# Relative attention's last slots: SP's stores ahead of a read, and half of the last batch's stores on ScalarE

## The chip, the cores and the metric

The kernel runs on one core of a Trainium2 chip. The metric is the device time of one execution in microseconds (us). The profile is of one execution on the same core, with times counted from the start of its span.

## What is computed

Two layers of a gated network over 64 batches of 128 tokens with 128 features. Each layer is a cross attention to 77 context tokens and then a mixture of experts, each added to `x` behind a gate. The change lies in the second layer's attention, which adds learned values for the relative position of query and key:

```python
scores = jnp.einsum('bhqd,bhkd->bhqk', q, k)
rel_k = rel_key_table[ids]                       # ids: clip(q - k) for each query and key
scores = scores + jnp.einsum('bhqd,qkd->bhqk', q, rel_k)
attn = jax.nn.softmax(scores / sqrt(hd), axis=-1)
out = jnp.einsum('bhqk,bhkd->bhqd', attn, v)
out = out + jnp.einsum('bhqk,qkd->bhqd', attn, rel_value_table[ids])   # the relative values
x = x + jnp.tanh(g_xattn[1]) * (out @ Wo + bo)
```

After it come the layer norm of the new `x` and the second mixture of experts.

## The kernel before, in words

`relative_attention` is one block in which each of the five engines runs its own program, written as slots: slot n works on batch n and on its neighbours, from slot -4 to slot 67. Slots 4 to 59 are a hardware loop of two slots a turn, the others are written out. The engines meet through semaphores alone. `p` is the parity of a batch, `o` the other one, and most buffers exist once for each.

The relative values take a way of their own. TensorE multiplies the probabilities with the value table, four groups a batch (`relative`, L1595), ScalarE copies each group to `rel_all` (`copy_relative`, L1739, semaphore `rel_copied`). What is wanted of it are the blocks of one query each, which lie on a diagonal, so it goes through DRAM: SP issues eight stores a batch, one for each query position `c` within a group (`write_relative`, L1510, 8 KB each in rows of 32 bytes, in two halves of four), and then one read of 64 KB back into `rel` (`read_relative`, L1516), which waits on `r_out` until all eight stores of its batch have landed. GpSimd adds `rel` to the mixed values (`add_relative`, L1799) and divides by the row sums (`divide`, L1806). TensorE turns the result (`fin_turn`, L1632), ScalarE and VectorE take its high and low parts (L1753, L1906), TensorE multiplies by the output weights (`fin_project`, L1642 and L1643), VectorE adds to `x_all` (`residual`, L1927) and takes statistics (L1933).

The turned values and the product share one PSUM bank (`fin_ps`), so `fin_turn` of batch n also waits on `x_ready` for the residual of batch n - 1.

In slot n, SP does `read_relative(n - 2)`, then the first half of `write_relative(n - 1)`, `read_queries(n + 2)`, the second half, and `write_queries(n + 3)`. In slot 64 the calls for queries are empty, since there is no such batch: what is left is the read of batch 62 and the eight stores of batch 63. In slot 65 it is the read of batch 63. SP executes in this order, so a waiting DMA holds those behind it.

The block ends when all engines are done. The layer norm's constants (L95 to L120), the router (`r1`) and the experts (`f1`) follow in blocks of their own.

Of the kernel before, what the change touches and what calls it, by code (L numbers as in the profile page):

```python
# [13 lines left out]
P = 128  # L14
# [3 lines left out]
HD = D // NH  # L18
# [6 lines left out]
QC = 8  # L25
# [28 lines left out]
def wait(eng, sem, value):  # L54

    if isinstance(value, int) and value <= 0:
        return
    eng.wait_ge(sem, value)  # L58


def inside(n, lo, hi):

    return lo <= n < hi if isinstance(n, int) else True


def slots(eng, first, lo, hi, last, body):

    for n in range(first, lo):
        body(n, n % 2)
    if hi > lo:  # L70
        with eng.Fori(0, (hi - lo) // 2) as i:
            for r in range(2):
                body(2 * i + (lo + r), (lo + r) % 2)
    for n in range(max(lo, hi), last):
        body(n, n % 2)
# [1330 lines left out]
def relative_attention(nc, B, io, x_all, stats, mean, rstd, xn_shift, ident, gates, ctx_t, tables, attention):  # L1406
# [6 lines left out]
    with ExitStack() as ctx:  # L1413
        def sb(n, s, d=F32):
            return ctx.enter_context(nc.sbuf_tensor("a1_" + n, s, d))
# [7 lines left out]
        def sem(n):  # L1423
            return ctx.enter_context(nc.semaphore("a1_" + n))
# [17 lines left out]
        rel_all = [sb(f"rel_all{p}", [P, QG, QC * HD]) for p in range(2)]  # L1442
# [22 lines left out]
        r_written = [t.rearrange("(g c) (h d) -> c h g d", c=QC, d=HD) for t in r_dram]  # L1465
# [3 lines left out]
        q_out, q_in, r_out, r_in = ([sem(f"{n}{p}") for p in range(2)] for n in ("q_out", "q_in", "r_out", "r_in"))  # L1469
# [6 lines left out]
        rel_ready, rel_copied = sem("rel_ready"), sem("rel_copied")  # L1476
# [8 lines left out]
        def products(a, b):  # L1485

            return [(a[0], b[0]), (a[0], b[1]), (a[1], b[0])]

        with nc.Block(name="a1") as block:
            @block.sync  # L1490
            def _(sp):
                sp.wait_ge(attention.emptied, 32)

                def write_queries(n, p):
                    if inside(n, 0, B):
                        sp.wait_ge(rows_low, n + 1)
                        sp.dma_start(q_written[p], q_parts[p][:, :, :].rearrange("q a (d h) -> q (a d) h", d=HD)
                                     ).then_inc(q_out[p], 16)

                def read_queries(n, p):  # L1500
                    if inside(n, 0, B):
                        sp.wait_ge(q_out[p], (n - p) * 8 + 16)
                        wait(sp, score_ready, 4 * n - 4)
                        sp.dma_start(q_pos[p][:, :, :], q_read[p]).then_inc(q_in[p], 16)

                def write_relative(n, p, half):
                    if inside(n, 0, B):
                        sp.wait_ge(rel_copied, 4 * n + 4)
                        for c in range(QC // 2 * half, QC // 2 * (half + 1)):
                            sp.dma_start(r_written[p][c], rel_all[p][c:P:QC, :, HD * c:HD * (c + 1)]  # L1510
                                         ).then_inc(r_out[p], 16)

                def read_relative(n, p):
                    if inside(n, 0, B):
                        sp.wait_ge(r_out[p], (n - p) * QC * 8 + QC * 16)
                        sp.dma_start(rel[p][:, :, :].rearrange("q h d -> q (h d)"), r_dram[p]).then_inc(r_in[p], 16)  # L1516

                def slot(n, p):
                    o = 1 - p
                    read_relative(n - 2, p)  # L1520
                    write_relative(n - 1, o, 0)
                    read_queries(n + 2, p)
                    write_relative(n - 1, o, 1)
                    write_queries(n + 3, o)

                slots(sp, FIRST, LO, HI, LAST, slot)

            @block.tensor
# [148 lines left out]
            def _(act):  # L1677
                act.wait_ge(attention.loaded, 16 * len(attention.loads))

                def high_output():  # L1680
                    act.wait_ge(weights_ready, 1)
                    nc.scalar.activation(w_out[0][:, :], w_o[:, :], ACT.Copy).then_inc(w_out_high, 1)
# [7 lines left out]
                def high_parts(n, p):  # L1690
                    o = 1 - p
                    if inside(n, -2, B):
                        act.wait_ge(proj_ready, n + 3)
                        if inside(n + 1, 0, B):
                            wait(act, score_ready, 4 * n)
                            last = nc.scalar.activation(k_t[o][0][:, :], prep_ps[:, K_COLS], ACT.Identity,
                                                        bias=b_k[:, 0:1])
                        if inside(n, 0, B):
                            wait(act, mix_ready, n - 1)
                            last = nc.scalar.activation(value[p][:, :, 0:HD],  # L1700
                                                        prep_ps[0:KC, V_COLS].rearrange("k (h d) -> k h d", d=HD),
                                                        ACT.Copy)
                        if inside(n + 2, 0, B):
                            wait(act, q_out[p], (n + 2 - p) * 8)
                            nc.scalar.activation(q_parts[p][:, 0, :], prep_ps[:, ROW_COLS], ACT.Copy)
                            wait(act, q_head_ready, 2 * n + 2)
                            last = nc.scalar.activation(q_t[p][0][:, :], prep_ps[:, Q_COLS], ACT.Identity,
                                                        bias=b_q[:, 0:1])
                        last.then_inc(proj_high, 1)
# [7 lines left out]
                def exp(n, u):  # L1717
                    if inside(n, 0, B):
                        act.wait_ge(shifted, 4 * n + u + 1)
                        nc.scalar.activation(prob[u][:, :, :], prob[u][:, :, :], ACT.Exp, scale=SCALE).then_inc(exped, 1)  # L1720

                def high_prob(n, p, u):
                    if inside(n, 0, B):
                        act.wait_ge(prob_ready, 4 * n + u + 1)
                        wait(act, rel_ready, 4 * n + u - 7)
                        wait(act, mix_ready, n - 1)
                        nc.scalar.activation(prob_t[p][0][:, 4 * u:4 * u + 4, :],  # L1727
                                             trans_ps[u % 2][0:KC, :].rearrange("k (g r) -> k g r", g=4),
                                             ACT.Copy).then_inc(prob_high, 1)

                def copy_relative(n, p, u):
                    if inside(n, 0, B):
                        act.wait_ge(rel_ready, 4 * n + u + 1)
                        if u == 0:
                            wait(act, r_out[p], (n - p) * QC * 8)
                            wait(act, r_in[p], (n - p) * 8)
                        if u == 3:
                            wait(act, mixed_ready, n - 1)
                        nc.scalar.activation(rel_all[p][:, 4 * u:4 * u + 4, :].rearrange("r g w -> r (g w)"),  # L1739
                                             rel_ps[:, 0:4 * QC * HD], ACT.Copy).then_inc(rel_copied, 1)  # L1740

                def copy_rows(n):
                    if inside(n, 0, B):
                        act.wait_ge(mix_ready, n + 1)
                        wait(act, rows_turned, n)
                        nc.scalar.activation(mixed_rows[:, :, :].rearrange("r u q -> r (u q)"), rows_ps[:, :],
                                             ACT.Copy).then_inc(rows_copied, 1)
# [7 lines left out]
                def slot(n, p):  # L1755
                    o = 1 - p
                    if isinstance(n, int) and n == -2:
                        high_output()
                    high_prob(n - 1, o, 2)
                    exp(n, 0)  # L1760
                    high_prob(n - 1, o, 3)
                    copy_relative(n - 1, o, 1)
                    exp(n, 1)
                    high_parts(n, p)
                    copy_relative(n - 1, o, 2)
                    high_prob(n, p, 0)
                    high_mixed(n - 3, o)
                    exp(n, 2)
                    high_prob(n, p, 1)
                    copy_relative(n - 1, o, 3)  # L1770
                    copy_rows(n - 1)
                    exp(n, 3)
                    normalize(n + 4, p)
                    copy_xn(n + 3, o)
                    copy_relative(n, p, 0)
# [319 lines left out]
```

## Time and profile before

| | |
|---|---|
| median of 3 runs | 2180.55 us (2179.08 to 2180.61) |
| the profiled execution's own time | 2174.02 us |
| its span, first to last instruction | 2172.1 us |
| granted TensorE clock over the span | 0.972 |
| TensorE busy over the span | 94% |
| second attention's last slots (62 to 67) | about 1745 to 1774.5 us of the span |
| second router and expert scores | about 1774.5 to 1821.7 us |

A line of the timeline gives the start in us, the duration, the engine, the line of the kernel, what is written and read, and in brackets how long the engine had been idle and what ended that. "SPq" and "ACTq" are the DMA commands that SP and ScalarE issue; the duration is that of issuing, not of the transfer.

### The profile page before, as it was taken

How to read it: one execution, taken by the hardware profiler on the slowest of the kernel's cores; microseconds unless marked ns; L12 is line 12 of the kernel's file. 1: busy time of each engine (PE TensorE's matmuls, PEld its weight loads, DVE VectorE, ACT ScalarE, POOL GpSimd, SP SyncE). 2: the span in 40 equal slices, each digit the busy share in tenths (PEclk: the TensorE clock that was granted, in tenths of full speed). 3: DMA queues.
4: the chain of work that ended last, by engine and by line, in shares of the span. 5: the costliest groups of instructions: out<-in, count | busy, mean ns of one | idle time of the engine just before them, and what ended most of it. 6: DMA issues, size and time to landing. Idle time of an engine off the chain costs nothing. (4 is left out here: it accounts for less than half of the span.)

```text
span 2172.1 us, 82958 instructions
## 1 busy us (share of the span) xinstructions
PE 2031.3 (94%) x28380; PEld 1567.1 (72%) x28380; DVE 1903.7 (88%) x4323; ACT 1573.5 (72%) x3516; POOL 1571.2 (72%) x1456
## 2 busy tenths in 40 slices
PE   3899999976999999999999799999999967999999
PEld 2788888863666666666665689999999944666666
DVE  5799999987888888988988789999999968888888
ACT  3788888876555655556555578888888756888887
POOL 1577676743666666666666799999999933888887
PEclk9899999988999999999999899999999977999999
DMA  5100000002422223222220355555555520000000
GB/s 166 28 6 6 6 6 7 6 3 64 111 85 86 78 82 87 82 79 89 79 77 29 63 81 90 83 90 83 90 83 90 83 59 1 15 10 14 10 14 15
DMA packets 476443, 121.41 MB, mean 56 GB/s; under 512 B 431879, under 2 KB 446855, under 8 KB 475604
## 3 DMA queue, kind: packets, MB, share of 16 engines
q1 hardware_dynamic: 476084, 120.41, 25.1%
q8 instruction: 42, 0.69, 0.1%
q14 instruction: 29, 0.24, 0.0%
q10 hardware_dynamic: 288, 0.07, 0.0%
HBM read 106.51 MB, written 13.89 MB: 55 GB/s over the span
## 5 line engine op out<-in xcount | busy, mean ns | idle before, releaser
L1242 POOL TENSOR_TENSOR f_low<-f_hidden,f_high 128x512 f16<-128x512 f32 x336 | 442.2, 1321 | 217.3 <-ACT f_high L1174 215.4
L1200 DVE TENSOR_TENSOR f_hidden<-f_hidden,f_share 128x512 f32<-128x512 f32 x336 | 374.2, 1114 | 0.0
L1389 POOL TENSOR_TENSOR f_low<-f_hidden,f_high 128x512 f16<-128x512 f32 x256 | 296.4, 1159 | 74.3 <-ACT f_high L1332 74.3
L1180 ACT ACTIVATE f_act_out<-f_gate 128x512 f32<-128x512 f32 x336 | 200.3, 596 | 192.8 <-PE f_gate L1144 192.8
L1223 DVE SCALAR_TENSOR_TENSOR f_hidden<-f_up,f_act_out 128x512 f32<-128x512 f32 x336 | 229.6, 683 | 82.6 <-PE f_up L1144 50.7
L1174 ACT ACTIVATE f_high<-f_hidden 128x512 f16<-128x512 f32 x336 | 210.5, 627 | 72.8 <-DVE f_hidden L1200 71.6
L1154 PE MATMUL f_y<-w_high,f_high 128*128 128x128 f16 x1344 | 242.4, 219 | 2.2 <-POOL f_low L1242 2.2
L1790 POOL TENSOR_TENSOR a_q_head_high<-a_q_t_high,a_head_mask 128x2048 f16<-128x2048 f16 x64 | 233.0, 3640 | 14.9 <-DVE a_value L1877 7.4
L1154 PE MATMUL f_y<-w_low,f_high 128*128 128x128 f16 x1344 | 242.4, 219 | 0.0
L1154 PE MATMUL f_y<-w_high,f_low 128*128 128x128 f16 x1344 | 242.4, 219 | 0.0
L1790 POOL TENSOR_TENSOR a_q_head_low<-a_q_t_low,a_head_mask 128x2048 f16<-128x2048 f16 x64 | 233.1, 3642 | 0.0
L1375 DVE SCALAR_TENSOR_TENSOR f_hidden<-f_in,f_act_out 128x512 f32<-128x512 f32 x256 | 175.4, 685 | 49.9 <-ACT f_act_out L1339 49.9
L1339 ACT ACTIVATE f_act_out<-f_in 128x512 f32<-128x512 f32 x256 | 152.9, 597 | 65.5 <-PE f_in L1301 60.0
L1573 PE MATMUL a_score<-a_k_t_high,a_q_head_high 128*128 128x77 f16 x1024 | 186.5, 201 | 3.1 <-DMA a_q_pos<-queries 2.9
L1313 PE MATMUL f_y<-w_high,f_high 128*128 128x128 f16 x1024 | 184.8, 219 | 2.2 <-DVE x_all L1353 0.6
L1575 PE MATMUL a_score<-table_low,a_q_pos 128*128 128x77 f16 x1024 | 186.7, 202 | 0.0
L1575 PE MATMUL a_score<-table_high,a_q_pos 128*128 128x77 f16 x1024 | 186.7, 202 | 0.0
L1573 PE MATMUL a_score<-a_k_t_high,a_q_head_low 128*128 128x77 f16 x1024 | 186.5, 201 | 0.0
L1573 PE MATMUL a_score<-a_k_t_low,a_q_head_high 128*128 128x77 f16 x1024 | 186.3, 201 | 0.0
L1313 PE MATMUL f_y<-w_high,f_low 128*128 128x128 f16 x1024 | 184.6, 219 | 0.0
L1313 PE MATMUL f_y<-w_low,f_high 128*128 128x128 f16 x1024 | 184.6, 219 | 0.0
L1900 DVE TENSOR_TENSOR a_prob_t_low<-a_trans,a_prob_t_high 77x512 f16<-77x512 f32 x256 | 166.4, 670 | 10.9 <-ACT a_prob_t_high L1727 10.5
(279 smaller groups left out, 8165.8 us busy)
## 6 DMA issues: line engine op xcount, KB each, us to landing
f_share<-expert_shares SPq DMA_DIRECT2D x128, 256.0 KB, 3.2
a_q_pos<-queries SPq DMA_DIRECT2D x64, 512.0 KB
f_share<-expert_shares SPq DMA_DIRECT2D x128, 128.0 KB, 3.0
relative_values<-a_rel_all SPq DMA_DIRECT2D x512, 8.0 KB
x_all<-in_x SPq DMA_DIRECT2D x4, 1024.0 KB, 8.0
f_share<-expert_shares SPq DMA_DIRECT2D x128, 32.0 KB, 1.8
queries<-a_q_parts SPq DMA_DIRECT2D x64, 64.0 KB, 3.2
a_rel<-relative_values SPq DMA_DIRECT2D x64, 64.0 KB, 2.1
```

Of the source, the lines that this page charges most:

```text
L1154: mm = nc.tensor.matmul(dst, h[r][:, own], w_down[part][:, m, :], start=(m == 0 and t == 0 and k == 0), stop=(m == M - 1 and k == 2), skip ...
L1174: nc.scalar.activation(high[r][:, :], hidden[r][:, :], ACT.Copy).then_inc(high_ready, 1)
L1180: nc.scalar.activation(act_out[m % RING][:, :], gate_ps[m % BANKS][:, :], ACT.Silu, scale=1.0 / WSCALE).then_inc(act_ready, 1)
L1200: nc.vector.tensor_tensor(hidden[r][:, :], hidden[r][:, :], share[k][:, :, :].rearrange("p t q -> p (t q)"), ALU.mult).then_inc(scaled, 1)
L1223: nc.vector.scalar_tensor_tensor(out=hidden[r][:, :], in0=up_ps[m % BANKS][:, :], scalar=1.0 / WSCALE, in1=act_out[r][:, :], op0=ALU.mult, ...
L1242: nc.gpsimd.tensor_tensor(low[r][:, :], hidden[r][:, :], high[r][:, :], ALU.subtract).then_inc(low_ready, 1)
L1313: mm = nc.tensor.matmul(dst, h[m % RING][:, own], w_down[part][:, m, :], start=(c == 0 and t == 0 and k == 0), stop=(c == per - 1 and k == 2),
L1375: nc.vector.scalar_tensor_tensor(out=dst, in0=src, scalar=scalar, in1=a, op0=op, op1=ALU.mult).then_inc(hidden_ready, 1)
L1389: nc.gpsimd.tensor_tensor(low[k][:, :], hidden[k][:, :], high[k][:, :], ALU.subtract).then_inc(low_ready, 1)
L1573: nc.tensor.matmul(dst, q[:, QC * g:QC * (g + 1), :], t[:, :], start=(k == 0), stop=False)
L1575: mm = nc.tensor.matmul(dst, q_pos[p][:, g, :], key_table[k][:, 0, window], start=False, stop=(k == 1))
L1790: nc.gpsimd.tensor_tensor(q_head[p][k][:, :, :], q_t[p][k][:, :].unsqueeze(2).broadcast_to([P, P, NH]), head_mask[:, :].unsqueeze(1).broad ...
```

## The change

Two edits, both for slots of the unrolled end. `late(n)` holds for slots 64 and on: there SP's `read_relative(n - 2)` stands behind the stores of batch n - 1. `by_scalar(n)` holds for batch 63 alone: the second half of its stores is left out of SP's program, and ScalarE issues them, behind `copy_rows(63)` in slot 64.

```diff
+        def late(n):
+            return isinstance(n, int) and n >= B
+        def by_scalar(n):
+            return isinstance(n, int) and n == B - 1
...
                 def write_relative(n, p, half):
-                    if inside(n, 0, B):
+                    if inside(n, 0, B) and not (half == 1 and by_scalar(n)):
                         sp.wait_ge(rel_copied, 4 * n + 4)
                         for c in range(QC // 2 * half, QC // 2 * (half + 1)):
                             sp.dma_start(r_written[p][c], rel_all[p][c:P:QC, :, HD * c:HD * (c + 1)]
...
                 def slot(n, p):
                     o = 1 - p
-                    read_relative(n - 2, p)
+                    if not late(n):
+                        read_relative(n - 2, p)
                     write_relative(n - 1, o, 0)
                     read_queries(n + 2, p)
                     write_relative(n - 1, o, 1)
+                    if late(n):
+                        read_relative(n - 2, p)
                     write_queries(n + 3, o)
...
+                def write_relative(n, p):
+                    if inside(n, 0, B) and by_scalar(n):
+                        act.wait_ge(rel_copied, 4 * n + 4)
+                        for c in range(QC // 2, QC):
+                            act.dma_start(r_written[p][c], rel_all[p][c:P:QC, :, HD * c:HD * (c + 1)]
+                                          ).then_inc(r_out[p], 16)
...
                     copy_rows(n - 1)
+                    write_relative(n - 1, o)
                     exp(n, 3)
```

In the order of SP's instructions, the end of the attention block reads like this before, from the read of batch 61 (slot 63) on; the stores are L1510, the reads L1516:

```order
L1516 DMA a_rel<-relative_values 128x128 [waits a1_r_out1]
L1510 DMA relative_values<-a_rel_all 16x16x8 [waits a1_rel_copied]
L1510 DMA relative_values<-a_rel_all 16x16x8 x3
L1510 DMA relative_values<-a_rel_all 16x16x8 [waits a1_rel_copied]
L1510 DMA relative_values<-a_rel_all 16x16x8 x3
L1516 DMA a_rel<-relative_values 128x128 [waits a1_r_out0]
L1510 DMA relative_values<-a_rel_all 16x16x8 [waits a1_rel_copied]
L1510 DMA relative_values<-a_rel_all 16x16x8 x3
L1510 DMA relative_values<-a_rel_all 16x16x8 [waits a1_rel_copied]
L1510 DMA relative_values<-a_rel_all 16x16x8 x3
L1516 DMA a_rel<-relative_values 128x128 [waits a1_r_out1]
```

And this is the same place of SP's program in the changed kernel, where lines have moved by eight:

```order
L1524 DMA a_rel<-relative_values 128x128 [waits a1_r_out1]
L1518 DMA relative_values<-a_rel_all 16x16x8 [waits a1_rel_copied]
L1518 DMA relative_values<-a_rel_all 16x16x8 x3
L1518 DMA relative_values<-a_rel_all 16x16x8 [waits a1_rel_copied]
L1518 DMA relative_values<-a_rel_all 16x16x8 x3
L1518 DMA relative_values<-a_rel_all 16x16x8 [waits a1_rel_copied]
L1518 DMA relative_values<-a_rel_all 16x16x8 x3
L1524 DMA a_rel<-relative_values 128x128 [waits a1_r_out0]
L1524 DMA a_rel<-relative_values 128x128 [waits a1_r_out1]
```

Batch 62's read has moved from ahead of batch 63's stores to behind them, and four of these eight stores are gone from SP.

On ScalarE the four stand here in the changed kernel, in slot 64, between the copy of batch 63's mixed rows and the high parts of batches 62 and 63:

```order
L1771 ACTIVATE a_mixed_t_high<-a_mix 128x128 [waits a1_y_ready,a1_mixed_turned]
L1750 ACTIVATE a_rel_all<-a_rel 128x256 [waits a1_mixed_ready,a1_rel_ready]
L1764 ACTIVATE a_mixed_rows<-a_rows 128x512 [waits a1_rows_turned,a1_mix_ready]
L1757 DMA relative_values<-a_rel_all 16x16x8 [waits a1_rel_copied]
L1757 DMA relative_values<-a_rel_all 16x16x8 x3
L1771 ACTIVATE a_mixed_t_high<-a_mix 128x128 [waits a1_y_ready,a1_mixed_turned] x2
```

All of ScalarE's other instructions keep their order. The loop's slots are the same in both kernels.

## Rows read from the trace of the kernel before

**Rows 1.** The page: TensorE in 40 slices of the span, and the chain that ended last

```profile
PE   3899999976999999999999799999999967999999
...
PE 16%; issue 0%; DVE 0%; ACT 0%; POOL 0%; DVEq 0%
```

**Rows 2.** Who waited for whom, 1744 to 1775 us: us in total, times, longest

```profile
POOL a_mixed L1799 <- DMA a_rel<-relative_values: 25.5, 4, 7.3
...
SPq L1516 <- DMA relative_values<-a_rel_all: 6.9, 4, 2.1
```

**Rows 3.** Timeline of SP, 1744 to 1775 us: reads (L1516) and stores (L1510)

```profile
1745.39 0.34 SPq L1516 DMA_DIRECT2D a_rel<-relative_values  x1
1745.78 5.72 SPq L1510 DMA_DIRECT2D relative_values<-a_rel_all  x8
1752.84 0.34 SPq L1516 DMA_DIRECT2D a_rel<-relative_values  x1
1754.78 5.11 SPq L1510 DMA_DIRECT2D relative_values<-a_rel_all  x8
1762.06 0.33 SPq L1516 DMA_DIRECT2D a_rel<-relative_values  x1
1762.43 5.10 SPq L1510 DMA_DIRECT2D relative_values<-a_rel_all  x8
1768.86 0.33 SPq L1516 DMA_DIRECT2D a_rel<-relative_values  x1
```

**Rows 4.** Timeline of GpSimd (POOL), the adding of the values read, batches 60 to 63

```profile
1748.49 0.45 POOL L1799 TENSOR_TENSOR a_mixed<-a_mixed,a_rel 128x128 f32<-128x128 f32 x1 [6.01 <-DMA a_rel<-relative_values]
...
1763.82 0.45 POOL L1799 TENSOR_TENSOR a_mixed<-a_mixed,a_rel 128x128 f32<-128x128 f32 x1 [7.29 <-DMA a_rel<-relative_values]
...
1770.84 0.45 POOL L1799 TENSOR_TENSOR a_mixed<-a_mixed,a_rel 128x128 f32<-128x128 f32 x1 [6.09 <-DMA a_rel<-relative_values]
```

**Rows 5.** Timeline of ScalarE, 1754 to 1775 us

```profile
1754.37 0.38 ACT L1739 ACTIVATE a_rel_all<-a_rel 128x256 f32<-128x256 f32 x1 [0.35 <-PE a_rel L1595]
...
1759.89 0.38 ACT L1739 ACTIVATE a_rel_all<-a_rel 128x256 f32<-128x256 f32 x1 [0.74 <-PE a_rel L1595]
1760.17 0.59 ACT L1746 ACTIVATE a_mixed_rows<-a_rows 128x512 f32<-128x512 f32 x1
1765.32 0.28 ACT L1753 ACTIVATE a_mixed_t_high<-a_mix 128x128 f16<-128x128 f32 x1 [4.55 <-PE a_mix L1632]
```

**Rows 6.** Timelines of TensorE and VectorE: the last two batches' turn and residual

```profile
1771.83 0.48 PE L1632 MATMUL a_mix<-ident,a_mixed 128*128 128x128 f32 x1 [5.25 <-POOL a_mixed L1806]
```

```profile
1765.63 0.29 DVE L1906 TENSOR_TENSOR a_mixed_t_low<-a_mix,a_mixed_t_high 128x128 f16<-128x128 f32 x1 [2.93 <-ACT a_mixed_t_high L1753]
1766.62 0.29 DVE L1927 TENSOR_TENSOR x_all<-x_all,a_mix 128x128 f32<-128x128 f32 x1 [0.70 <-PE a_mix L1643]
...
1774.57 0.27 DVE L100 TENSOR_TENSOR ln_diff<-stats 128x64 f32<-128x64 f32 x1 [0.31 <-PEq L1489]
```

**Rows 7.** Issue of stores elsewhere: SP's timeline near 1736 us, and all 512

```profile
1736.47 2.50 SPq L1510 DMA_DIRECT2D relative_values<-a_rel_all  x4
```

```profile
L1510 SPq DMA_DIRECT2D relative_values<-a_rel_all x512: 532/610/2061, 1227.7 to 1766.9; - x171
```

**Rows 8.** A DMA command of ScalarE's at the kernel's start

```profile
1.17 0.45 ACTq L1986 DMA_DIRECT2D gates<-in_gates  x1
```

**Rows 9.** Stretches: us, then each engine's busy time, granted clock, DMA share, GB/s

```profile
1762.43:1767.53 5.10, 1.08 (x5) 0.53 (x5) 1.15 (x4) 0.28 (x1) 0.86 (x2) 0.50 0.19 23
...
1784.00:1794.00 10.00, 6.10 (x44) 3.09 (x36) 9.04 (x30) 9.07 (x24) 5.87 (x8) 1.00 0.04 16
1794.00:1800.00 6.00, 4.39 (x18) 2.06 (x19) 5.18 (x18) 4.63 (x15) 1.35 (x2) 0.50 0.00 0
```

**Rows 10.** The chain that ended last, its first pieces: the second experts

```profile
1821.71 0.04 issue
...
1822.34 0.43 PE f_in L1300
```

## Prediction, written before the changed kernel ran

> **What bounds the kernel now.** I read the page first. TensorE is busy nearly throughout, the dips in the 40 slices are few, and one lies near the 33rd slice, around 1740 to 1790 us, where the second attention ends and the second router begins. The chain that ended last covers only the last 16% of the span [rows 1]: it begins at 1821.71, with the first products of the second experts [rows 10]. It says nothing on the attention's end, so that had to be read from waits and timelines. The stages are blocks with a meeting of all engines between them, so a microsecond taken off the last batch of the attention should come off the whole, unless the next stage gives it back.
>
> The waits between 1744 and 1775 us name the limit there: GpSimd waits 25.5 us in four waits for the relative values to come back from DRAM, up to 7.3 us each. SP itself waits 6.9 us in four waits for stores to land [rows 2]. SP's timeline shows the cause. For batch 63 it issues eight stores from 1762.43 for 5.10 us, to 1767.53; the last lands so that the read goes out at 1768.86 [rows 3]; the add starts at 1770.84 [rows 4] and `fin_turn` at 1771.83; the next stage's first instruction starts at 1774.57 [rows 6]. Batch 63's stores could have gone at 1759.89 + 0.38 = 1760.27, when ScalarE had its last copy [rows 5], but SP stood in front of the read of batch 62, which went out at 1762.06 because the stores of 62, issued until 1759.89, were not down before [rows 3].
>
> **The change, part by part.** *The stores ahead of the read.* After the last copy of batch 62 (1754.37 + 0.38 = 1754.75) SP's first store began at 1754.78, 0.03 us later [rows 3, 5]. So batch 63's begin at 1760.30 in place of 1762.43: 2.13 us earlier. Four of them take 2.50 us where nothing is in their way [rows 7], so SP is done at 1762.80.
>
> *Half of the stores on ScalarE.* A DMA command of its at the start took 0.45 us [rows 8], for another shape; SP's stores take 0.61 us in the median of 512 and 2.06 at the most [rows 7]. Neither row shows this store on this queue. I bound it by 0.45 and 2.06 us and take SP's 0.61, the same command in the same shape. ScalarE is free from 1760.27, or from 1760.17 + 0.59 = 1760.76 if the DMA stands behind the copy of rows [rows 5], and the last of four is issued between 1762.8 and 1763.3; I take 1763.0. Behind it on ScalarE stands the high part of batch 62, at 1765.32 before [rows 5], so this hides in 4.55 us of idle time. It costs something only if the four stores take over 5 us. There were eight in a row on SP (5.10 us), now there are four and four side by side (2.5 us).
>
> *Batch 63, call it chain A.* From the last store's issue to the read SP took 1.34 us (1751.50 to 1752.84), 2.17 (1759.89 to 1762.06) and 1.33 (1767.53 to 1768.86) in batches 61 to 63 [rows 3]. I take 1.75, between them, since this landing has two queues behind it; the read goes out at 1763.0 + 1.75 = 1764.75. From read to add it was 3.10, 1.76 and 1.98 us in batches 60, 62 and 63 [rows 3, 4]; I take 1.98, and from add to `fin_turn` 1771.83 - 1770.84 = 0.99 us [rows 4, 6]. That gives `fin_turn` of batch 63 at 1767.7. The bounds: 1762.8 + 1.33 + 1.76 + 0.99 = 1766.9, and 1763.3 + 2.17 + 3.10 + 0.99 = 1769.6.
>
> *Batch 62, chain B.* Its read is late now: it goes out behind SP's four stores, at 1762.80 + 0.04 = 1762.84 (the step from a command to the next in rows 3), 0.78 us after 1762.06. Everything of batch 62 moves by that: its residual from 1766.62 + 0.29 = 1766.91 to 1767.69 [rows 6]. This matters, since `fin_turn` of batch 63 waits for that residual too. With 0.03 us from engine to engine, as from 1765.32 + 0.28 to 1765.63 [rows 5, 6], it can't be before 1767.7.
>
> *The sum.* The later of the two chains decides: 1767.7 by either. Against 1771.83 that is 4.1 us, and this is close to a ceiling, because chain B has no faster step in any row. When two chains with spread of their own stand level, their maximum is later than either; chain A reaches to 1769.6 on its own. I take 0.3 us off for it: 3.8 us. The profiled execution then has a span of 2168.3 us and an own time of 2174.02 - 3.8 = 2170.2 us. It lies 6.53 us below the median of the runs before, and I carry the difference over: 2180.55 - 3.8 = 2176.75 us, or 0.17% less.
>
> *What is moved and costs nothing.* The loop's slots are unchanged. Nobody but GpSimd waits for batch 62's read, and its add had stood idle for 7.29 us [rows 4]. DMA capacity: while SP issues its eight stores the 16 DMA engines are busy for 0.19 of the time [rows 9]; twice the rate asks for about 0.4.
>
> **The Trainium skill.** "DMA: Bandwidth & Descriptors", section "Issuing engines are not separate DMA queues", says that DMAs begun by different engines run on the same 16 DMA engines and interleave, and that starting them on several engines saves only the sequencer's time to issue, usually small beside the transfer. By this rule the second edit is worth little; by the rows issuing is 5.10 us of the 6.43 from the first store to the read, so here it is the large part.
>
> **The rivals.**
>
> *The two queues share what sets the pace (chance 0.17).* If eight stores take 5.10 us however they are split, they are all out at 1760.30 + 5.10 = 1765.40, and SP, at half pace, comes to the read of batch 62 then: 3.34 us late in place of 0.78. Its residual ends at 1766.91 + 3.34 = 1770.25, and `fin_turn` of 63 starts at 1770.3: a gain of 1.5 us, 2179.0 us. For it: stores reach 2.06 us where the queue is full [rows 7]. Against it: the DMA engines are at 0.19 [rows 9]. [...]
>
> *Nothing comes through (0.06).* The next stage could wait for something that doesn't move. Its weights are fetched only inside its own block, so I see no such thing; 2180.5 us.
>
> *More than the sum (0.10).* The clock granted in the router falls from 1.00 in 1784 to 1794 us to 0.50 in 1794 to 1800 us [rows 9]. It is at 2.4 GHz in the first and at 1.2 in the second, after a stretch in which TensorE was busy for 6.10 of 10 us. The second expert product took 0.43 us in the chain, at 1822.34 [rows 10]. When the block begins 4 us earlier the falls may lie elsewhere: at 4.39 us of matmuls in the 6 us at the low clock, up to about 2.2 us are in play, in either direction. 2174.6 us at the good end.
>
> *Slower (0.07).* ScalarE's stores are slow, by one mechanism: a cost of issue on its queue for these rows of 32 bytes. At 1.81 us each, the last is issued when SP's last was before (1760.3 + 4 x 1.81 = 1767.54), and the gain is gone; at 2.06 us it ends at 1768.54, 1.0 us late, and the time is 2181.6 us. The high parts of batch 62, queued behind on ScalarE, would then be late as well. To be slower by over 0.2% it takes 2.9 us a store (1760.3 + 11.6 = 1771.9, 4.4 us late): 2184.9 us.
>
> **How the numbers follow.** The forecast, 3 to 4.4 us of gain, has the remaining 0.60. About 0.2% (4.36 us) is what a measurement of this kernel can tell from no change. The forecast lies just under it: of its 0.60 some 0.22 fall above, with the run's own scatter (the three runs spread by 1.5 us) and the clock; with the 0.10 of the larger gain that is 0.32 for faster. Same is the rest, 0.38 + 0.17 + 0.06 = 0.61, and slower 0.07. The range reaches from the good end of the clock, 2174.8, to 2179.8, which takes in the shared pace with scatter and leaves out the case of nothing, the slower one and a little at the fast end, 0.17 in all.
>
> **What would show it.** In the changed kernel's trace: four stores by ScalarE's queue from 1760.3 to 1760.8 us on, side by side with four of SP's, each at about 0.6 us; the read of batch 62 at about 1762.8 and that of batch 63 at about 1764.8, 4.1 us earlier than before; GpSimd's last wait down from 6.09 to about 2 us; TensorE's last turn waiting for VectorE's residual as much as for GpSimd; and the next stage's first instruction near 1770.7. Stores of 1.2 us each would speak for the shared pace. If the attention ends 4 us earlier and the experts begin less or more than 4 us earlier, the clock in the router did it. The prediction is wrong if landing behind two queues takes over 3 us, or if the router's stage gives the time back.

## The result, and the profile after

The changed kernel takes 2174.82 us in the median of 20 runs, where the kernel before takes 2179.03 us in 20 runs beside it. The ratio is 0.9983, with a 95% interval of 0.9975 to 0.9992: 0.17% faster. The interval does not reach 1, so the kernel is faster, and by less than the 0.2% that the prediction set as the bound between same and faster.

The profiled execution alone would mislead. Its span is 2177.6 us, 5.5 us longer than that of the profile before. The length was there ahead of the change's place: the third of the layer norms' stages began at 1200.41 us in place of 1194.32, and ScalarE's last copy of relative values ended at 1769.25 in place of 1760.27 [rows 5]. What can be compared is the stretch from that last copy to the first instruction of the next stage, called the tail from here on. Before it is 1774.57 - 1760.27 = 14.30 us [rows 5, 6], after it is 1779.91 - 1769.25 = 10.66 us: 3.64 us less. No command that the edits touch runs ahead of the last copy.

These are SP's and ScalarE's commands after the last copy, in the timeline of the changed kernel, the counterpart of [rows 3, 5]:

```profile
1769.28 2.49 SPq L1518 DMA_DIRECT2D relative_values<-a_rel_all  x4
1771.81 0.60 SPq L1524 DMA_DIRECT2D a_rel<-relative_values  x1
...
1773.42 0.33 SPq L1524 DMA_DIRECT2D a_rel<-relative_values  x1
```

```profile
1768.87 0.38 ACT L1750 ACTIVATE a_rel_all<-a_rel 128x256 f32<-128x256 f32 x1 [0.74 <-PE a_rel L1606]
1769.15 0.59 ACT L1764 ACTIVATE a_mixed_rows<-a_rows 128x512 f32<-128x512 f32 x1
1769.29 2.79 ACTq L1757 DMA_DIRECT2D relative_values<-a_rel_all  x4
```

SP starts 0.03 us and ScalarE 0.04 us after the copy, and they issue side by side. SP's four take 2.49 us, as when it is alone [rows 7]; ScalarE's four take 2.79 us. ScalarE issues during its own copy of rows. The read of batch 62 goes out 2.56 us after the copy and that of batch 63 at 4.17 us; before it was 1.79 and 8.59 us [rows 3].

GpSimd's adds and divisions, TensorE's two turns and VectorE's last instructions show which of the two batches is waited for (the counterparts of [rows 4, 6]):

```profile
1773.96 0.46 POOL L1818 TENSOR_TENSOR a_mixed<-a_mixed,a_rel 128x128 f32<-128x128 f32 x1 [8.28 <-DMA a_rel<-relative_values]
...
1775.30 0.45 POOL L1818 TENSOR_TENSOR a_mixed<-a_mixed,a_rel 128x128 f32<-128x128 f32 x1 [0.39 <-DMA a_rel<-relative_values]
1775.83 0.41 POOL L1825 TENSOR_TENSOR a_mixed<-a_mixed,a_rden 128x128 f32<-128x128 f32 x1
```

```profile
1774.96 0.47 PE L1643 MATMUL a_mix<-ident,a_mixed 128*128 128x128 f32 x1 [4.05 <-POOL a_mixed L1825]
...
1777.20 0.45 PE L1643 MATMUL a_mix<-ident,a_mixed 128*128 128x128 f32 x1 [0.47 <-DVE x_all L1946]
```

```profile
1776.77 0.29 DVE L1946 TENSOR_TENSOR x_all<-x_all,a_mix 128x128 f32<-128x128 f32 x1 [0.70 <-PE a_mix L1654]
...
1779.91 0.27 DVE L100 TENSOR_TENSOR ln_diff<-stats 128x64 f32<-128x64 f32 x1 [0.31 <-PEq L1497]
```

Batch 63's values are ready for the turn at 1775.83 + 0.41 = 1776.24. Batch 62's residual ends at 1777.06, and the turn starts at 1777.20, with VectorE named in the brackets where GpSimd stood before [rows 6]. So batch 62's chain decides, by 0.8 us.

The next stage gives nothing back: from its first instruction to the experts' first piece in the chain that ended last it is 47.28 us, and 47.14 us before [rows 6, 10].

```profile
1827.19 0.04 issue
```

The landmark matters. From ScalarE's last copy of batch 62 to that of batch 63 it is 1769.25 - 1761.86 = 7.39 us in this profile and 1760.27 - 1754.75 = 5.52 us in the one before [rows 5], although no edited command runs there. ScalarE's first copy of batch 63 stood 2.01 us for the read of batch 61, which it did not before:

```profile
1761.48 0.38 ACT L1750 ACTIVATE a_rel_all<-a_rel 128x256 f32<-128x256 f32 x1
...
1764.71 0.38 ACT L1750 ACTIVATE a_rel_all<-a_rel 128x256 f32<-128x256 f32 x1 [2.01 <-DMA a_rel<-relative_values]
```

```profile
1755.56 0.39 ACT L1739 ACTIVATE a_rel_all<-a_rel 128x256 f32<-128x256 f32 x1
```

Counted from the last copy of batch 62 the gain of this pair is thus only 1.77 us; counted from that of batch 61 (1743.46 and 1752.25 us), with a batch that differs the other way, it is 3.45 us. In the second profile of each kernel (below) it is 1.12 and 2.72 us, and 3.91 us for the tail. No run shows what decides which batch waits. The edits can't do it by a wait, since their commands come later.

### The profile page after: what moved, and what is told of

It reads as the page before. It is cut to its first block and busy times, and to the rows that moved or that the text cites. A ratio compares the mean times of both kernels' runs of the same rounds, so it can differ in the third digit from the quotient of the medians.

```text
span 2177.6 us, 82958 instructions
## 1 busy us (share of the span) xinstructions
PE 2036.7 (94%) x28380; PEld 1570.3 (72%) x28380; DVE 1904.6 (87%) x4323; ACT 1578.6 (72%) x3516; POOL 1571.9 (72%) x1456
```

## The experiments

The theory under test: the tail is set by the later of two chains, batch 63's (stores, read, add) and batch 62's (its read, behind SP's stores, and its residual, which frees the PSUM bank). The rivals: one of the two edits alone is the whole gain; the two queues share a pace; the queue of ScalarE has a cost of its own. The times of the table are counted from the end of the last copy, which is the end of the last `a_rel_all` row of ScalarE in each profile.

| kernel | read of 62 issued | read of 63 issued | turn of 63 | tail | ratio to before, 95% |
|---|---|---|---|---|---|
| before | 1.79 | 8.59 | 11.56 | 14.30 | |
| before, again | 1.99 | 8.80 | 11.77 | 14.50 | |
| changed | 2.56 | 4.17 | 7.95 | 10.66 | 0.9983 (0.9975 to 0.9992) |
| changed, again | 2.56 | 4.17 | 7.88 | 10.59 | |
| first edit alone | 5.18 | 6.48 | 10.49 | 13.20 | 1.0005 (0.9996 to 1.0014) |
| second edit alone | 1.69 | 6.24 | 9.14 | 11.88 | 0.9987 (0.9978 to 0.9996) |
| all eight on ScalarE | 1.66 | 6.64 | 9.41 | 12.15 | 0.9997 (0.9986 to 1.0008) |
| read behind three stores | 1.92 | 4.46 | 7.34 | 10.08 | 0.9977 (0.9966 to 0.9988) |
| and the wait moved | 3.89 | 6.40 | 9.33 | 12.05 | 0.9973 (0.9962 to 0.9984) |
| half on GpSimd | 2.57 | 4.16 | 8.08 | 10.79 | one run |

The ratios of the first four experiments are to 30 runs of the kernel before beside them (median 2179.21 us), that of the wait moved to 17 others (2185.19 us); differences between ratios of the two groups are not to be read to the last digit.

**The first edit alone.**

```diff
         def by_scalar(n):
-            return isinstance(n, int) and n == B - 1
+            return False
```

> The first edit alone: SP issues all eight stores of batch 63 ahead of the read of batch 62, ScalarE issues none. The measure is the tail: from the end of ScalarE's last copy of relative values to the first instruction of the next stage. It was 14.30 us before and 10.66 us with both edits. My theory (batch 62's chain, whose read is pushed back, decides): stores end 5.13 us after the copy, the read of batch 62 goes out at 5.17 us, the turn of batch 63 follows 5.0 to 5.4 us behind it, the tail is 12.9 to 13.3 us, a gain of 1.0 to 1.4 us, and TensorE's last turn waits for VectorE's residual and not for GpSimd. Rival (early stores are the whole gain, ScalarE's help is nothing): tail 10.7 us.

SP's stores end 5.14 us after the copy, which ended at 1768.06, and the read of batch 62 follows at once, 3.39 us later than before. The timelines of SP, with stores of batch 62 in the first row, and of TensorE:

```profile
1765.62 7.58 SPq L1518 DMA_DIRECT2D relative_values<-a_rel_all  x9
...
1774.54 0.33 SPq L1524 DMA_DIRECT2D a_rel<-relative_values  x1
```

```profile
1778.55 0.45 PE L1643 MATMUL a_mix<-ident,a_mixed 128*128 128x128 f32 x1 [0.47 <-DVE x_all L1946]
```

The tail is 13.20 us, inside the forecast, and the turn waits for VectorE. Pulling stores ahead of a read is worth 1.1 us here, not 3.6. The whole time, 1.0005, doesn't show even that: 1.1 us is 0.05%, or 0.9995, which is just outside the interval that begins at 0.9996. Whether scatter or something outside the tail did that stays open; so the 1.1 us rests on the tail of one profile.

**The second edit alone.**

```diff
         def late(n):
-            return isinstance(n, int) and n >= B
+            return False
```

> The second edit alone: ScalarE issues four of batch 63's stores, SP reads batch 62 first and then issues the other four. My theory: SP's four start behind the read, 2.2 us after the copy, and end at 4.7 us; the read of batch 63 goes out at 6.0 us, the turn is at 8.9 us and waits for GpSimd, the tail is 11.7 us: a gain of 2.6 us against 14.30. Rival (ScalarE's help is the whole gain, the order on SP is nothing): tail 10.7 us. Rival (the two queues share a pace): the stores of both take 1.2 us each while they run side by side, tail 13 us or more.

SP's and ScalarE's timelines:

```profile
1761.32 0.33 SPq L1524 DMA_DIRECT2D a_rel<-relative_values  x1
1761.69 2.83 SPq L1518 DMA_DIRECT2D relative_values<-a_rel_all  x4
1765.87 0.33 SPq L1524 DMA_DIRECT2D a_rel<-relative_values  x1
```

```profile
1759.67 2.61 ACTq L1757 DMA_DIRECT2D relative_values<-a_rel_all  x4
```

```profile
1768.77 0.48 PE L1643 MATMUL a_mix<-ident,a_mixed 128*128 128x128 f32 x1 [2.44 <-POOL a_mixed L1825]
```

The tail is 11.88 us (forecast 11.7), and the turn waits for GpSimd again. SP's four stores took 2.83 us here, where their start met ScalarE's last, and ScalarE's four, nearly alone, 2.61 us. ScalarE's help is the larger part, 2.4 of the 3.6 us, but it needs the order on SP for the rest. The two single gains, 1.1 and 2.4 us, add up to 3.5, about what both together give.

**All eight on ScalarE.**

```diff
-                    if inside(n, 0, B) and not (half == 1 and by_scalar(n)):
+                    if inside(n, 0, B) and not by_scalar(n):
...
-                        for c in range(QC // 2, QC):
+                        for c in range(QC):
```

with `late` false, as in the second edit alone.

> ScalarE issues all eight stores of batch 63, SP has only the reads, in the order of before. My theory: at the 0.70 us a store that ScalarE took for four, the last is issued 5.6 us after the copy, the read of batch 63 goes out at 7.0 us, the turn is at 9.9 us and waits for GpSimd, the tail is 12.6 us. ScalarE's high part of batch 62 waits behind the stores until 5.65 us, 0.6 us late, which nobody feels. Rival (a cost of ScalarE's queue that grows with what is in it): stores of over 1 us each, tail 15 us or more, longer than before.

ScalarE's commands and its next instruction, the high part of batch 62:

```profile
1760.91 5.25 ACTq L1757 DMA_DIRECT2D relative_values<-a_rel_all  x8
1766.27 0.28 ACT L1771 ACTIVATE a_mixed_t_high<-a_mix 128x128 f16<-128x128 f32 x1 [4.90 <-PE a_mix L1643]
```

Eight take 5.25 us, 0.66 a store, where I had expected 0.70; the tail is 12.15 us, 0.45 under the forecast. The rival of a queue that gets slower as it fills is out for eight stores. A store costs ScalarE's queue nearly what it costs SP's (5.10 us for eight [rows 3]).

**The read behind three stores.** SP: three stores of batch 63, the read of 62, one store; ScalarE has four as in the changed kernel.

```diff
-                    if inside(n, 0, B) and not (half == 1 and by_scalar(n)):
+                    if inside(n, 0, B):
...
-                        for c in range(QC // 2 * half, QC // 2 * (half + 1)):
+                        cut = QC // 2 - 1 if by_scalar(n) else QC // 2
+                        for c in ((range(cut, QC // 2) if half else range(cut)) if by_scalar(n)
+                                  else range(QC // 2 * half, QC // 2 * (half + 1))):
...
-                    write_relative(n - 1, o, 1)
                     if late(n):
                         read_relative(n - 2, p)
+                    write_relative(n - 1, o, 1)
```

> As the changed kernel, but SP puts the read of batch 62 behind three of its four stores, and one store behind the read. My theory (the pushed back read of batch 62 decides, the chain of batch 63 has 0.8 us to spare): the read goes out 1.95 us after the copy in place of 2.56, the read of batch 63 at 4.25 in place of 4.17, the turn at about 7.2, the tail is 9.9 to 10.1 us, 0.6 us less than 10.66. Rival (batch 63's chain decides): tail 10.7 us or a little more. The whole time moves by less than a measurement can tell.

SP's timeline, GpSimd's last adding and TensorE's last turn:

```profile
1767.13 1.84 SPq L1520 DMA_DIRECT2D relative_values<-a_rel_all  x3
1769.02 0.60 SPq L1526 DMA_DIRECT2D a_rel<-relative_values  x1
1769.66 0.53 SPq L1520 DMA_DIRECT2D relative_values<-a_rel_all  x1
1771.56 0.33 SPq L1526 DMA_DIRECT2D a_rel<-relative_values  x1
```

```profile
1773.44 0.45 POOL L1820 TENSOR_TENSOR a_mixed<-a_mixed,a_rel 128x128 f32<-128x128 f32 x1 [1.37 <-DMA a_rel<-relative_values]
```

```profile
1774.44 0.48 PE L1645 MATMUL a_mix<-ident,a_mixed 128*128 128x128 f32 x1 [0.53 <-POOL a_mixed L1827]
```

The tail is 10.08 us, 0.58 less than the changed kernel's, by moving one DMA command past one other. Now the two chains do stand level: GpSimd is done at 1774.39 and batch 62's residual at 1774.23, and the releaser is GpSimd again. Against the kernel before it is 0.23% faster; a measurement of the whole doesn't tell it from the changed kernel (0.9977 and 0.9983, with intervals that overlap).

**The wait moved.** On top of that, ScalarE's first copy of a batch no longer waits on `r_in`; SP and ScalarE wait on it ahead of the stores.

```diff
                         if u == 0:
                             wait(act, r_out[p], (n - p) * QC * 8)
-                            wait(act, r_in[p], (n - p) * 8)
...
+                        if half == 0:
+                            wait(sp, r_in[p], (n - p) * 8)
                         sp.wait_ge(rel_copied, 4 * n + 4)
...
+                        act.wait_ge(r_in[p], (n - p) * 8)
                         act.wait_ge(rel_copied, 4 * n + 4)
```

> As the kernel with the read behind three stores, and besides, ScalarE's first copy of a batch's relative values no longer waits for the read of two batches ago: the wait stands on SP and ScalarE ahead of the stores that overwrite the DRAM buffer, where it belongs. ScalarE stood 51.0 us in 55 such waits before, two of them of 4.16 and 2.01 us in the last slots, the rest 0.7 us on average in the loop. My theory: in the loop TensorE has no gap for it to fill and nothing changes there; in slots 61 to 64 ScalarE's stalls of about 6 us go, but SP's eight stores a batch and their landing stay, 7 to 9 us a batch, so 1 to 4 us come off before the last copy, and the tail stays at 10.1 us. Whole time 0.997 to 0.996 of before. Rival (SP's stores alone set the pace of the last slots): the last copy comes earlier but its stores wait for those of batch 62, the tail grows by as much, whole time as the kernel with three stores, 0.9977.

ScalarE's wait for the read is gone, but idle time came in its place. The groups name what ended the idle time ahead of the copies, with the time in us and the number of times; first the kernel before, then this one:

```profile
  DMA a_rel<-relative_values: 51.0, 55
  PE a_rel L1595: 8.6, 30
```

```profile
  PE a_rel L1610: 59.0, 131
  DMA relative_values<-a_rel_all: 2.6, 2
```

The sum is 59.6 us before and 61.6 us here, and 60.6 us in the kernel with three stores, on which this one builds. (Of the expectation's two waits in the last slots, 4.16 us stands in the profile before and 2.01 us in that of the changed kernel.) In the tail SP is behind: batch 62's stores began only at 1765.51 us, with the read of 61 in front of them from 1765.08, and one row of eleven stores covers both batches.

```profile
1765.08 0.34 SPq L1528 DMA_DIRECT2D a_rel<-relative_values  x1
1765.51 8.32 SPq L1522 DMA_DIRECT2D relative_values<-a_rel_all  x11
1773.88 0.60 SPq L1528 DMA_DIRECT2D a_rel<-relative_values  x1
```

The tail grows to 12.05 us, as the rival said, and the ratio stays at 0.9973. My theory fell on the tail, which did not stay at 10.1 us. On the whole time the measurement can't choose: the interval holds both the 0.997 of the theory and the rival's 0.9977. By these rows SP, with its stores and their landing, holds the last slots once ScalarE is not held; this is read from one profile.

**Half on GpSimd.** The four stores are on GpSimd, with a semaphore of their own, ahead of `add_relative(62)`.

```diff
+                def write_relative(n, p):
+                    if inside(n, 0, B) and by_scalar(n):
+                        pool.wait_ge(rel_copied, 4 * n + 4)
+                        for c in range(QC // 2, QC):
+                            pool.dma_start(r_written[p][c], rel_all[p][c:P:QC, :, HD * c:HD * (c + 1)]
+                                           ).then_inc(r_pool, 16)
...
                     mask_queries(n + 2, p, 0)
+                    write_relative(n - 1, o)
```

> As the changed kernel, but GpSimd and not ScalarE issues the four stores of batch 63, ahead of its add for batch 62, with a semaphore of their own. If only the number of stores per queue matters, the tail is 10.7 us as with ScalarE. No row shows what such a store costs on GpSimd's queue; from the tail follows where it lies: at 1.5 us a store the last is out 6 us after the copy, the read of batch 63 at 7.5 us, and the tail is 13 us. GpSimd's add of batch 62 stands behind it and would be late from 4.7 us on.

```profile
1771.18 2.46 POOL L1830 DMA_DIRECT2D relative_values<-a_rel_all  x4 [4.62 <-ACT a_rel_all L1755]
```

They begin 0.32 us after the copy, where SP's begin 0.03 us after it, and take 0.6 us each; the tail is 10.79 us. I had thought 1.5 us a store possible. Between ScalarE and GpSimd as the issuer of the second half the tails differ by 0.1 to 0.2 us, no more than they repeat to.

**Before and changed, again.**

> The kernel before once more, to see how far the tail repeats. My theory reads gains of 0.6 to 4 us from single profiles, so the tail has to come within 0.4 us of 14.30 us, although the time of the whole execution moves by several us. If it lies over 1 us off, differences below that in single profiles show nothing.

> The changed kernel once more: tail within 0.4 us of 10.66 us, TensorE's last turn again waiting for VectorE's residual, and the stage from the next stage's first instruction to the experts 47.0 to 47.4 us, as in all runs so far.

The tail comes out at 14.50 and 10.59 us, 0.2 and 0.07 us from the first profiles, with VectorE again as the changed kernel's last releaser and 47.06 us to the experts. The last copy, though, ended at 1772.95 us in the second profile of the same kernel and at 1760.27 in the first. The tail repeats to 0.2 us where the whole time of the kernel before scatters by 8.7 us in 20 runs.

Nor does the tail follow the stretch ahead of it. With the read of batch 62 ahead of SP's stores, that read went out at 1.66 us with all eight on ScalarE, where the stretch from batch 62's last copy to batch 63's was short (5.70 us), and at 1.69 us with the second edit alone, where it was long (7.34 us).

## Why the prediction was right, and where a size was off

*What bounds the end.* Right: GpSimd's wait for the read of batch 63, stretched by SP's order. TensorE's turn waited for GpSimd before [rows 6]. With eight stores on SP or split, the read of batch 63 follows the last of them, and the tail moves with it until batch 62's chain is the later one.

*The stores.* Right in place and nearly in size: 0.03 us after the copy, 2.49 us for SP's four (2.50 taken), the last of ScalarE's out at 2.83 us (1763.0, or 2.73 us, taken). The store on ScalarE's queue, which no row had shown, comes to 0.66 us alone and 0.70 us beside SP's (0.61 taken, for the command without the step to the next).

*Chain B.* The read of batch 62 goes out at 2.56 us; 2.57 was forecast. By moving the whole chain along, the prediction took 1.76 us from read to add, the fastest of its three rows. It was 2.15 us, 2.07 in the second profile, and 1.84 to 2.28 us in the seven others behind the prediction. The residual to the turn took 0.14 us and not 0.03. So the turn stands at 7.95 us, where 1767.7 meant 7.4 by the sum and 7.7 with the allowance.

*Chain A.* It was faster than taken: 1.34 us from the last store to the read (1.75 taken), and so GpSimd was done at 6.99 us. Its bounds left out the 2.06 us a store that the prediction had named as the upper bound; nothing came near it here. The store of 2.06 us stands in the loop of the kernel before, at 1240.79 us, right behind a read of the queries, and the DMA engines were busy for 0.71 of its time. The last slots have no such read.

*The step that failed is "the later of the two chains decides: 1767.7 by either".* They did not stand level; batch 62's was 0.8 us behind. The term that was mis-sized is the time from read to add in chain B, 1.76 us taken and 2.15 measured. The 0.3 us that I took off for two level chains covered, by luck and not by its reason, more than half of the 0.52 us that chain B lost. The read behind three stores shows what a level stand is worth: 0.58 us of tail. The sum said 3.8 us, the tail gave 3.64 in one pair of profiles and 14.50 - 10.59 = 3.91 in the other.

*The rivals.* No shared pace of 1.2 us a store: 2.49 us for SP's four beside ScalarE's four. A small part is shared: the queue that starts second loses some of its pace, 2.79 against 2.61 us for ScalarE's four, and 2.83 against 2.49 us for SP's four with the second edit alone. The DMA engines were busy for 0.37 of the time from 1770.30 to 1773.00 us, close to the 0.4 that the prediction estimated from 0.19. Nothing was given back: 47.0 to 47.5 us from the next stage's start to the experts in all ten profiles, so at most 0.5 us of any difference lies there, and the clock in the router brought no larger gain. The Trainium skill, "DMA: Bandwidth & Descriptors", section "Issuing engines are not separate DMA queues", says that issuing from several engines saves only the time to issue. The traces agree: from the end of batch 63's last store to its read it was 1.3 to 1.4 us with one queue and with two. The section calls that time usually small beside the transfer. Here eight small stores are issued for 5.1 us and the last is down 1.3 us later, so the time to issue is the thing to save.

*The whole.* 0.17% was forecast and 0.17% measured. That it is this close owes something to chance, since the interval is 0.17% wide. The time itself, 2174.82 us, lies 1.9 us under the 2176.75 us forecast and only just inside the range, whose lower end is 2174.8. Most of that comes from the base: the prediction started from 2180.55 us, the median of three runs, and the median of 20 is 2179.03. The lower end was also worked out two ways, 2174.6 as the good end of the clock and 2174.8 in the range.

## What to carry to other kernels

When a chain through DRAM ends a stage, look at how long its commands take to issue, and split them over queues whose engines are idle there. Moving commands ahead of a waiting one pays only as long as the one pushed back has slack: write down both chains and put the command where they come level. And when a kernel's executions scatter by more than the change can bring, measure from a landmark just ahead of the change to one just behind it, which repeated to 0.2 us here, and look at the stretch ahead of the landmark as well.

## What the runs showed of the hardware

Three queues issue this store of 256 rows of 32 bytes at nearly the same cost: in the median of their rows 0.61 us on SP, 0.63 on ScalarE and 0.57 on GpSimd. From the copy that releases them to the first store it was 0.03 to 0.04 us on SP and ScalarE and 0.32 us on GpSimd. SP's and ScalarE's side by side slow each other little: four on ScalarE took 2.79 us beside SP's and 2.61 us nearly alone. ScalarE issued them while its own copy of 0.59 us was running. The read of 64 KB took 0.60 us to issue in place of 0.33 where it followed SP's own stores at once, with ScalarE's stores beside them and, in the first edit alone, without.
